# Splitting the first expert's weights: moved from the middle of the routing to its end

**Profile.** The page is one execution under the profiler, slowest core; times in us unless marked ns, Lnnn a source line. Parts: engine busy times, 40 slices in busy tenths (PEclk is TensorE's granted clock), DMA queues, the critical chain, the costliest instruction groups (busy, mean ns, idle before and its releaser), DMA issues. The chain is left out here.

```text
span 4117.9 us, 51878 instructions
## 1 busy us (share of the span) xinstructions
PE 3640.8 (88%) x18748; PEld 2543.4 (62%) x18748; DVE 2403.7 (58%) x4263; ACT 1570.6 (38%) x2591; POOL 1514.8 (37%) x1317
## 2 busy tenths in 40 slices
PE   6999999995699998069869999999977999999998
PEld 3444444442588877058745555555536899889997
DVE  4666666664555687866556677666636333333332
ACT  2444444442233675931123343334431233233331
POOL 2556565654211691000033344333314232333331
PEclk8999999996899999589979999999987999999999
DMA  3333333322355673565433333233344234433322
GB/s 121 86 109 96 90 94 102 110 82 82 113 176 175 208 243 138 189 227 164 146 101 81 111 98 105 80 104 103 90 162 148 54 87 95 95 80 89 90 54 26
DMA packets 226223, 474.43 MB, mean 115 GB/s; under 512 B 43184, under 2 KB 61488, under 8 KB 220720
## 3 DMA queue, kind: packets, MB, share of 16 engines
q1 hardware_dynamic: 194224, 378.83, 30.3%
q0 software_dynamic: 17920, 41.95, 5.7%
q10 hardware_dynamic: 13824, 50.34, 3.0%
HBM read 246.04 MB, written 132.12 MB: 92 GB/s over the span
## 5 line engine op out<-in xcount | busy, mean ns | idle before, releaser
L417 ACT ACTIVATE a_probs<-a_pst 128x512 f32<-128x512 f32 (+3 forms) x1024 | 462.6, 503 | 994.3 <-PE a_pst L936 523.4
L673 DVE TENSOR_REDUCE a_negmax<-a_pa 128x2 f32<-128x1024 f32 x256 | 313.8, 1226 | 257.9 <-PE a_pa L919 257.4
L936 PE MATMUL a_pst<-a_q_stack,a_k_stack 97*128 97x512 f32 (+3 forms) x1024 | 377.6, 431 | 34.5 <-issue 22.0
L670 DVE CUSTOM_DVE_ANT_0 a_pa<-a_pa,a_mask_row 128x384 f32<-128x384 f32 (+2 forms) x512 | 225.4, 482 | 266.9 <-PE a_pa L919 266.4
L548 POOL TENSOR_TENSOR a_acc<-a_acc,a_probs 128x512 f32<-128x512 f32 x256 | 321.4, 1288 | 147.4 <-ACT a_probs L417 147.4
L936 PEld LDWEIGHTS a_pst<-a_q_stack,a_k_stack 97*128 97x128 f32 x1024 | 184.7, 195 | 266.4 <-ACT a_probs L417 163.5
L2491 PE MATMUL e_ph<-e_xt_hi,e_w_hi 128*128 128x320 f32 x1024 | 317.6, 310 | 1.5 <-issue 1.5
L2491 PE MATMUL e_ph<-e_xt_lo,e_w_hi 128*128 128x320 f32 x1024 | 317.4, 310 | 0.0
L2491 PE MATMUL e_ph<-e_xt_hi,e_w_lo 128*128 128x320 f32 x1024 | 317.3, 310 | 0.0
L2144 POOL DMA_INDIRECT out<-e_out,e_target_i x80 | 127.1, 1588 | 480.1 <-DVE e_out L2389 315.7
L2410 DVE TENSOR_TENSOR e_g_lo<-e_g,e_g_hi 128x640 fp32r<-128x640 f32 x128 | 106.1, 829 | 332.4 <-ACT e_g_hi L2238 332.4
(11 more groups left out here) (276 smaller groups left out, 9024.0 us busy)
## 6 DMA issues: line engine op xcount, KB each, us to landing
b_raw<-up_raw SPq DMA_DIRECT2D x96, 512.0 KB, 4.4
a_q_stack<-a_qk_hi SPq DMA_DIRECT2D x512, 64.0 KB, 2.0
a_k_stack<-a_qk_hi SPq DMA_DIRECT2D x512, 64.0 KB, 2.0
e_raw<-in_w SPq DMA_DIRECT2D x16, 2048.0 KB, 9.4
gate_raw<-f_out ACTq DMA_DIRECT2D x48, 512.0 KB, 2.6
f_work<-gate_raw SPq DMA_DIRECT2D x96, 256.0 KB, 4.5
up_raw<-f_out ACTq DMA_DIRECT2D x48, 512.0 KB, 4.3
a_ctx_raw<-in_ctx_t SPq DMA_DIRECT2D x16, 1024.0 KB, 8.0
```

The source lines that it names most:

```text
L417: act.activation(probs[:, k % 2, j, 0:(q1 - q0) * P], pst[:, n % NS, q0 * P:q1 * P], ACT.Exp, scale=SCALE).then_inc(s_exp, 1)
L670: dve.tensor_tensor_reduce(tile, tile, mask_row[:, PW - (k1 - k0) * P:PW], 1.0, -3.0e38, ALU.add, ALU.max, negmax[:, j + u, q:q + 1]).then ...
L673: dve.tensor_reduce(negmax[:, j:j + 2, q:q + 1], pa[:], AX.X, ALU.max).then_inc(s_max, 1)
L936: mm = pe.matmul(out[:, q0 * P:q1 * P], k_stack[0:NR, y % 2, j, k * P:(k + 1) * P], q_stack[0:NR, y % 2, j, q0 * P:q1 * P], start=True, st ...
```

**Starting point.**

- time, median of 3 (lowest, highest): 4116.81 us (4114.51, 4117.94)
- the profiled execution: time, span: 4119.7 us, 4117.9 us
- TensorE busy, share of the span: 88%
- VectorE, ScalarE, GpSimd: 58%, 38%, 37%
- transposes of two tiles in the steps around 3080 us / behind ScalarE's copy at 3069 us: 1.12 us / 1.91 us
- logits of a batch, in the same two places: 3.60 us / 4.39 us
- 16 pair matmuls of group 0, at 3100.91 us: 3.93 us
- granted TensorE clock, 3069 to 3080 us and 3166 to 3179 us: 0.84 and 0.50

**Reference program.**

```python
logits = xf @ router_w + router_b
probs = jax.nn.softmax(logits, axis=-1)
topk_p, topk_i = jax.lax.top_k(probs, K)
...
rank = jnp.arange(A) - starts[se]
keep = rank < cap
slot = jnp.where(keep, se * cap + rank, E * cap)
buf = jnp.zeros((E * cap + 1, d), x.dtype).at[slot].set(xf[st])
...
h = jax.nn.gelu(jnp.einsum('ecd,edf->ecf', buf, w1) + b1[:, None, :], approximate=False)
eo = jnp.einsum('ecf,efd->ecd', h, w2) + b2[:, None, :]
```

**Modification.** ScalarE's copy of the first expert's first-layer weights (`w1_high(0)`) goes from loop step 3 to behind the loop. The subtraction (`w1_low(0)`) goes from GpSimd, behind group 0, to VectorE, behind `find_fillers` and ahead of the first split of gathered rows. For group 0 (last batch 0) the exponential is taken at step 2 rather than 3, and the ranks at step 3 rather than 4. The other experts' weights are split as before.

```diff
-        exp_step = [b + 3 for b in last_batch]
-        rank_step = [b + 4 for b in last_batch]
+        exp_step = [b + 3 if b else 2 for b in last_batch]
+        rank_step = [b + 4 if b else 3 for b in last_batch]
...
         # gpsimd, in the loop over groups
-                if u == 0:
-                    w1_low(0)
...
         # scalar, in the loop over steps
-                if u == 3:
-                    w1_high(0)
+            w1_high(0)
             for s in range(CT):
                 turned(0, s)
...
         # vector
             find_fillers()
+            dve.wait_ge(s_w1_hi, 1)
+            dve.tensor_tensor(w1_lo[:], raw1[:], f32(w1_hi[:]), ALU.subtract).then_inc(s_w1_lo, 1)
             for s in range(CT):
                 turned(0, s)
```

**Predicted.** A chain of TensorE, ScalarE and VectorE steps, with no engine full, was taken to bound the routing. 4.9 + 7.0 + 0.8, about 12.7 us, less 3.75 gave about 9 us: 4107.9 us, 8 times in 10 between 4104.5 and 4112.5.

**After the run.** The kernel needs nearly the same time, 0.26% less.

The changed kernel takes 4104.71 us (median of 20 runs, 4098.34 to 4112.05) against 4116.92 us (20 runs) for the kernel before: ratio 0.9974, 95% interval [0.9965, 0.9983], that is 10.7 us less by the ratio (7.0 to 14.4). The profiled execution has a span of 4107.0 us against 4117.9 us.

What follows compares the result with a forecast made beforehand.

Steps and rivals of the forecast that it cites:

- main cause: Routing, group 1: VectorE's 7.89 us multiply is held by GpSimd's subtraction; TensorE's whole 7.01 us wait for the ranks goes.
- price: End of routing: the low part on VectorE takes about 4.45 us, starting the first split and expert about 3.75 us later.
- the rival of the prediction: Group 1's 7.89 us stall is not GpSimd's doing and stays; about 4118.7 us, no chance of its own given.
- The pairs behind the wait: Routing, behind TensorE's wait for the ranks: the pairs should run about 0.8 us faster.
- ScalarE's copy off the batches: Routing, between two batches: the 3.60 us wait and the slow transposes and logits behind it go, about 4.9 us.
- Later groups keep their lengths: Routing, later groups: they hang on VectorE and should keep their lengths; no gain or loss counted.
- The earlier ranks of group 0: Routing, first group: with them it is off VectorE in time, so the whole 7.01 us ranks wait goes.

**Why the prediction was right, and which terms were off.**

The forecast was 4107.9 us (4104.5 to 4112.5), about 9 us faster; measured were 4104.71 us, 10.7 us less by the ratio of 0.9974. The main cause and the price were foreseen; the gain was mis-sized by 1.2 us, and two smaller terms that were not foreseen cancel by chance. The median lies only 0.2 us above the lower end of the range, and it is 12.2 us below the median of the kernel before, while the traces show the routing 10.2 us shorter; that it fell inside is in part luck.

- **Main cause: VectorE no longer stalls behind GpSimd's subtraction. Right, sized 7.8 us, measured 9.0.** Before, GpSimd subtracted the first expert's weights for 8.83 us in the middle of the routing; a VectorE multiply of 128x64 that began 1.02 us later took 7.89 us, ended 0.08 us after the subtraction, and TensorE waited 7.01 us for the ranks behind it. With the subtraction moved away the multiply takes 0.22 us, the wait is gone, and TensorE reaches the next batch 9.01 us earlier over this step. That the overlap did it was shown by the kernel before with only group 0's ranks moved a step earlier: GpSimd subtracts as long as ever (8.84 us), but 2.74 us ahead of the multiply, which takes 0.23 us, the same step shortens by the same 9.01 us, and the stretch from the first router matmul to the first expert matmul falls from 121.68 to 113.03 us. So the rival of the prediction, that the stall is not GpSimd's doing and stays, falls. The Trainium skill, SBUF — State Buffer, section "Summary: rules for kernel authors", says that where a VectorE operation has two SBUF inputs and the GpSimd operation reads SBUF, the second one to issue "fully blocks" until the first finishes; the 7.89 us, ending with GpSimd's work, agree. Not all of VectorE was held: the reduction and the reciprocal just ahead of the multiply, with one input each, took their usual 0.22 and 0.20 us beside the same subtraction.
- **The pairs behind the wait were mis-sized.** Forecast was a gain of 0.8 us, a figure for which the prediction gave no source; the 16 matmuls took 3.93 us before and 2.39 after, 1.54 us. The ranks' matmuls just ahead of them, counted at nothing, took 0.91 us before and 0.50 after, 0.41 us more. These two make up nearly all of the 1.2 us between 7.8 and 9.0. Before, TensorE had idled 7 us ahead of them and the granted clock from 3100.91 to 3104.68 us was 0.59, so for part of the time at the lower of its two levels; after, it was 1.00 (2.4 GHz) in the same matmuls, which followed a batch without a wait.
- **ScalarE's copy off the batches: right.** The copy's wait and the slow matmuls behind it were forecast to give 4.9 us; the batch behind the copy starts 4.78 us earlier. With the copy alone put back the stretch is 4.53 us longer, and the transposes wait for the copy again, 3.04 us.
- **Later groups keep their lengths: wrong by 0.7 us.** The prediction held that the groups behind group 1 hang on VectorE and stay as long as they were. That step overlooked that group 1's one-hots on GpSimd and group 2's multiply on VectorE need not move by the same amount. They came to overlap; GpSimd's 2.32 us operation ended at 3098.44 us and the multiply at 3098.52, after 0.95 instead of 0.23 us. The prediction has no term for it. With only the ranks moved the same 0.95 us multiply appears, and 0.72 us are lost there.
- **The price at the end: right.** The split of gathered rows was forecast to come 3.75 us later; it cost 3.52: the subtraction takes 4.42 us on VectorE, and TensorE waits 4.16 us for the first split of gathered rows where it waited 0.65. A place a few instructions earlier did not give them back: with the subtraction in VectorE's 7 us wait for the filler matmuls the stretch fell by 0.76 us only (by 1.29 counted from the filler matmuls on), as a gathered tile then came late and TensorE waited 2.85 us for it.
- **The filler matmuls came 0.65 us earlier still**, a gain with no term in the sum: the small matmuls that rank the unused slots ran faster (the first 0.59 us before, 0.39 after). All four kernels with the earlier ranks show 0.39 us there, and both without them 0.59, so the earlier ranks may be behind it. As a gain of theirs it is not shown: from the ranks of group 2 to the filler matmuls the four took 42.05 to 42.91 us and the two 42.67 and 42.70, in one trace each, and one of the four, whose program up to there is that of the changed kernel, took 42.58 us against 42.05. The cause stays open.
- **The earlier ranks of group 0 were counted as part of the same gain, which was right but needs a word.** Either part alone removes the stall: moving only the ranks gave a ratio of 0.9977, moving only the weights' split 0.9974, both together 0.9974. They do not add up, since both take the same overlap away.

The sum, from the traces (the fifth loop step, the stall with its pairs, group 2's multiply, the filler matmuls, the price): -4.78 - 9.01 + 0.73 - 0.65 + 3.52 = -10.19 us of the routing. From the first expert matmul to the end it took 943.88 us before and 943.90 after, so the kernel kept what the routing won, as forecast. The single runs of one kernel differ by more than that (4098.34 to 4112.05 us); the intervals of the ratios hold the gain. Those of the four experiments overlap each other, and the split into terms rests on the traces, one execution of each kernel.

**What to carry to other kernels.**

When a tiny VectorE operation takes several us and ends with a GpSimd operation, what has to change is the time of one of the two; shifting a neighbour by a step can do nearly as much as moving the work (here 8.65 us against 10.19). Before a long VectorE operation is put into a wait, look at what the other engines do in that wait: here GpSimd was issuing the gathers that the next stage needs. Where executions of one kernel differ by more than the change is worth, count from an event just ahead of the change to one just behind it.

**What the runs showed that was not expected.**

VectorE also holds GpSimd up while it issues indirect DMAs. Beside the 4.42 us subtraction on VectorE, of two inputs in SBUF, the tenth gather of the changed kernel took GpSimd 4.45 us, and with the subtraction in VectorE's wait for the filler matmuls the fourth took 4.30. The first gather took 1.30 us with no such operation beside it; those behind it took 0.94 to 0.96 us, except the third, which took 2.98 us beside a 2.29 us VectorE operation:

```profile
3152.33 0.95 POOL L2134 DMA_INDIRECT e_x<-h,e_slot_token_i  x1 [0.30 <-issue]
3153.58 4.45 POOL L2134 DMA_INDIRECT e_x<-h,e_slot_token_i  x1 [0.30 <-issue]
```

These two lines are the timeline of GpSimd in the changed kernel; VectorE's subtraction there lasts from 3152.80 to 3157.22 us. A gather that began just ahead of it was not lengthened; each held one ended some 0.8 us after VectorE's operation. The experts' stage shows it again: five gathers that began 0.2 us behind the start of a 2.28 us subtraction took 2.88 to 2.90 us. The Trainium skill, SBUF — State Buffer, section "Who interferes with whom", reports a probe in which `tensor_tensor` did not stall GpSimd's DMAs, and gives as an inferred reason that it takes only the read side of the ports that the two engines share. The measurement of these gathers differs, and it decides here: they were held by such operations. GpSimd takes their row numbers from a table in SBUF; whether that read or the issue itself is held was not separated.

Two profiled executions on one chip, of kernels that are the same up to the routing, reached it 14.5 us apart (first router matmul at 3036.06 and 3050.60 us), while in all six profiles the part from the first expert matmul to the end took between 942.8 and 943.9 us. In these profiles most of the scatter arises ahead of the routing; its cause was not looked into.
